# Adding the experts' rows straight into the output of a decoder layer, with the residual stored there first

### Which function is being tuned?

```python
x = x + attn(layernorm(x), ...)
x = x + xattn(ctx_768, layernorm(x), mask, ...)
x = x + ffn(layernorm(x), ...)          # the residual is added to the experts' sum

def ffn(x, w_router, w1, b1, w2, b2):   # N = 4096 tokens, E = 8, K = 2, C = 768
    gate, eidx = top_k(softmax(xf @ w_router), K)
    gate = gate / sum(gate)
    # pos: place of each choice in its expert; keep = pos < C
    expert_in = zeros((E, C, D)).at[e_flat, p_flat].add(contrib)
    h = relu(einsum('ecd,edh->ech', expert_in, w1) + b1)
    expert_out = einsum('ech,eho->eco', h, w2) + b2
    y = sum(expert_out[e_flat, p_flat] * gate * keep)
```

### Which lines change?

The tensor `resid` goes. The first program stores the residual rows into the output, and the indirect DMAs of the second program add to the output's rows. The row numbers of unfilled slots lie behind the output's last row, as they lay in the spare rows before; they are now out of bounds, which the DMA is told to pass over. The copy at the end goes, and SyncE waits for both experts' last rows to have landed instead.

```diff
-            "resid": dram("resid", (SPARE + CAP, D), F32),
...
-                        sp.dma_start(scratch["resid"][0:SPARE, :].rearrange("(b s) d -> b s d", b=B)[rows(sec.x), :, :]
-                                     .rearrange("a (t p) d -> p (a t) d", p=P), xx[:]).then_inc(x2_out.sem, 16)
+                        sp.dma_start(out[rows(sec.x), :, :].rearrange("a (t p) d -> p (a t) d", p=P), xx[:]
+                                     ).then_inc(x2_out.sem, 16)
...
-        COPIES = 8
-        total = scratch["resid"][0:SPARE, :].rearrange("(k q r) d -> k q (r d)", k=COPIES, q=16)
-        final = out.rearrange("b s d -> (b s) d").rearrange("(k q r) d -> k q (r d)", k=COPIES, q=16)
...
-            sp.wait_ge(landed[1].sem, landed[1].at(E // 2, 0))
-            for k in range(0, COPIES, 2):
-                sp.dma_start(final[k], total[k]).then_inc(out_done, 16)
-            sp.wait_ge(out_done, COPIES * 16)
+            for j in range(2):
+                sp.wait_ge(landed[j].sem, landed[j].at(E // 2, 0))
...
-            act.wait_ge(landed[1].sem, landed[1].at(E // 2, 0))
-            for k in range(1, COPIES, 2):
-                act.dma_start(final[k], total[k]).then_inc(out_done, 16)
...
                         nc.gpsimd.indirect_dma_start(
-                            scratch["resid"], bass.IndirectOffsetOnAxis(to_row[j][:, t:t + 1], 0),
-                            oe[j][:, t, :], None, bounds_check=SPARE + CAP - 1, oob_is_err=True,
+                            out.rearrange("b s d -> (b s) d"), bass.IndirectOffsetOnAxis(to_row[j][:, t:t + 1], 0),
+                            oe[j][:, t, :], None, bounds_check=SPARE - 1, oob_is_err=False,
                             compute_op=ALU.add).then_inc(added[j].sem, 16)
```

More of the change, by code:

```diff
@@ L207, in decoder, with attention_and_routing @@
             ("rank", [P, T, E], F32), ("ident", [P, P], F32))}
-        attention_and_routing(nc, a, kept, scratch)
+        attention_and_routing(nc, a, kept, scratch, out)
         experts_and_combine(nc, a, kept, scratch, out)
-def attention_and_routing(nc, a, kept, scratch):
+def attention_and_routing(nc, a, kept, scratch, out):
     with ExitStack() as ctx:
@@ L1248, in experts_and_combine @@
         landed = [C_(f"rows_landed_{i}", 1, 1) for i in range(2)]
-        spare_made, out_done = sem("spare_made"), sem("output_stored")
+        spare_made = sem("spare_made")
         b1_in, b1_turned, b1_kept = sem("b1_loaded"), sem("b1_turned"), sem("b1_kept")
         b1_here = C_("b1_copied", 2)
-        COPIES = 8
-        total = scratch["resid"][0:SPARE, :].rearrange("(k q r) d -> k q (r d)", k=COPIES, q=16)
-        final = out.rearrange("b s d -> (b s) d").rearrange("(k q r) d -> k q (r d)", k=COPIES, q=16)
         block = ctx.enter_context(nc.Block())
```

### What does the profiler show before the change?

How to read it: one execution, slowest core, us unless ns; L and a number is a source line. 1 busy time by engine, 2 the same in 40 slices (tenths; PEclk the granted TensorE clock), 3 DMA queues, 4 the chain that set the end, 5 groups by cost and what they waited for, 6 DMA issues and landing times. The chain is left out here.

```text
span 2192.1 us, 33666 instructions
## 1 busy us (share of the span) xinstructions
PE 1911.4 (87%) x11823; PEld 1088.5 (50%) x11823; DVE 1123.5 (51%) x2376; ACT 780.6 (36%) x1210; POOL 391.1 (18%) x404
## 2 busy tenths in 40 slices
PE   3489989988999899899889998989899948999995
PEld 2146335633563365335534553455346335867764
DVE  7435764586448645855584558456843631202111
ACT  1042444255324533452445343534452713032130
POOL 1003201310141024002300230023004010312303
PEclk9589999999989999999999999999999968999998
DMA  7504200610170017001700260015000003523314
GB/s 247 54 11 92 29 2 33 112 16 2 41 117 3 2 41 119 1 2 52 108 2 1 78 83 2 20 62 68 2 11 8 1 14 112 130 86 65 92 48 105
DMA packets 101569, 113.51 MB, mean 52 GB/s; under 512 B 9216, under 2 KB 96097, under 8 KB 101256
## 3 DMA queue, kind: packets, MB, share of 16 engines
q1 hardware_dynamic: 87360, 89.17, 20.1%
q0 software_dynamic: 9984, 12.77, 3.3%
q10 hardware_dynamic: 4048, 9.29, 1.2%
HBM read 75.04 MB, written 42.53 MB: 54 GB/s over the span
## 5 line engine op out<-in xcount | busy, mean ns | idle before, releaser
L602 ACT ACTIVATE pr_x<-psum,key_bias,k_inv 128x512 f32<-128x512 f32 x416 | 300.2, 774 | 294.4 <-PE psum L860 283.8
L1132 DVE TENSOR_TENSOR xn_x<-xn_x,pr_x 128x1024 f32<-128x1024 f32 x240 | 292.3, 1218 | 53.0 <-ACT pr_x L602 51.2
L860 PE MATMUL psum<-qT,xk 64*64 64x512 f32 x2176 | 300.4, 622 | 2.5 <-DVE sumT_x L1137 1.6
L872 PE MATMUL psum<-pr_x,xv 64*64 64x512 f32 x2176 | 289.9, 603 | 0.0
L1012 DVE TENSOR_REDUCE nmax<-psum 128x1 f32<-128x512 f32 (+3 forms) x512 | 222.8, 484 | 72.7 <-PE psum L728 70.3
L586 ACT ACTIVATE pr_s<-psum 128x512 f32<-128x512 f32 x320 | 174.3, 607 | 211.6 <-PE psum L728 137.9
L715 PE MATMUL psum<-k_stack,q_stack 96*128 96x512 bf16 (+3 forms) x512 | 124.7, 324 | 68.0 <-DMA k_stack<-parts 37.8
L1347 PE MATMUL psum<-w,hT 128*128 128x256 f32 x768 | 166.4, 379 | 0.0
L1335 PE MATMUL psum<-xeT,w 128*128 128x384 f32 x512 | 166.4, 487 | 0.0
L480 POOL TENSOR_TENSOR inv_r<-var_r,minus_half 128x4 f32<-128x4 f32 x8 | 8.1, 1007 | 879.0 <-DVE var_r L987 879.0
L1295 ACT ACTIVATE hT<-psum,b 128x384 f32<-128x384 f32 x128 | 74.4, 581 | 237.8 <-PE psum L1335 237.8
(11 more groups left out here) (220 smaller groups left out, 2596.1 us busy)
## 6 DMA issues: line engine op xcount, KB each, us to landing
w<-in_L_ffn_w SPq DMA_DIRECT2D x16, 1024.0 KB, 9.8
parts<-pr_s SPq DMA_DIRECT2D x48, 256.0 KB, 2.1
q_stack<-parts SPq DMA_DIRECT2D x48, 256.0 KB, 9.1
k_stack<-parts SPq DMA_DIRECT2D x48, 256.0 KB, 20.3
cb<-in_ctx SPq DMA_DIRECT2D x8, 1152.0 KB
xe<-expert_in SPq DMA_DIRECT2D x8, 792.0 KB, 6.4
expert_in<-xn_x ACTq DMA_DIRECT2D x12, 512.0 KB, 8.6
xn_s<-in_x SPq DMA_DIRECT2D x8, 512.0 KB, 3.8
```

The lines of the kernel that those rows point to most:

```text
L602: nc.scalar.activation(pr_x[:, (2 * i + hh) % NPX, :], SX(k - 2 + hh), ACT.Exp, bias=bias, scale=k_inv[:, j * XH + h:j * XH + h + 1]).then ...
L860: mm(dst[to:to + XD, :], xk[lo:lo + XD, hp, j * P + to:j * P + to + XD], qT[lo:lo + XD, hp, :], start=True, stop=True, tile_position=(lo, to),
L872: mm(SUMS[rt][to:to + XD, :], xv[lo:lo + XD, j, 2 * hp + hh, :], pr_x[lo:lo + XD, (2 * i + hh) % NPX, :], start=j == 0, stop=j == KT - 1, ...
L1132: V.tensor_tensor(added, both_heads(i - 1) if j == 1 else added, both_heads(i), ALU.add).then_inc(tiles_added.sem, 1)
```

### What were the times without the change?

| | |
|---|---|
| time, median of 3 runs | 2188.95 us (2175.69 to 2201.05) |
| time of the profiled execution | 2193.86 us |
| its span | 2192.1 us |
| TensorE busy | 1911.4 us (87%) |
| VectorE busy | 1123.5 us (51%) |
| ScalarE busy | 780.6 us (36%) |
| GpSimd busy | 391.1 us (18%) |
| mean granted TensorE clock | 0.938 |
| moved by DMA | 113.51 MB, mean 52 GB/s |

### Did it help?

About level: a run takes 0.46% less time than it did.

| | before | after |
|---|---|---|
| time, median of 22 runs each | 2192.87 us (2175.69 to 2204.0) | 2180.61 us (2166.06 to 2197.0) |
| ratio of after to before, 95% interval | | 0.9954 [0.9933, 0.9975] |
| profiled execution: time, span | 2193.86 us, 2192.1 us | 2180.02 us, 2178.3 us |
| TensorE busy | 1911.4 us | 1910.2 us |
| mean granted TensorE clock | 0.938 | 0.937 |

The ratio stands for about 10 us less: 2192.87 x 0.0046 = 10.1 us, and by the interval's ends 5.5 to 14.7 us. It is not the quotient of the two medians; that would be 0.9944, or 12.3 us less, which lies inside the interval too. The 4.22 MB less are the copy, 4.19 MB of output. The forecast was 15.6 us less.

What follows compares the result with a forecast made beforehand. The prediction took the end as bound by the residual's copy by DMA, with nothing left to hide it. From 2189.0 us it took off 15.6 us, giving 2173.4 us; it predicted 2173 us, range 2160 to 2185 us.

Steps and rivals of the forecast that it cites:

- the copy at the end: After 2176 us nothing computes; the 16.1 us left are the residual's copy into the output, all on the path, and go.
- what the end becomes: End of the span: the landing of the last added row, near 2176.15 + 0.18 us plus a few tenths; 15.6 us less.
- The store of the residual: Ahead of the expert stage, per batch element: keeps its size, 512 KB landing in 3.2 us, only to another tensor.
- An adding issue: Expert stage: the added rows keep their 48 issues of 1555 ns each; somewhat longer ones hidden but for the last pair.
- slots passed over: Indirect adds: no cost seen in dropping unfilled slots, as the other indirect store already does in 989 ns an issue.
- The way to a slower kernel: Bounds-tested adds into the output: 1 us more on each of 48 unhidden issues, 48 against 15.6 us, 2221 us; slower chance 0.04.
- Under 1%: Whole kernel: 0.7% faster, under the 1% bound; chances 0.71 within 1%, 0.25 faster by over 1%, 0.04 slower.

### Why was the prediction right in direction and range, and one term too large?

- **The main cause: the copy at the end is no longer waited for, and that is the whole gain.** The prediction said so. With the copy alone taken out of the kernel before, the ratio was 0.9932 [0.9899, 0.9965], against 0.9954 [0.9933, 0.9975] for the whole change; with a copy of the same size put back into the changed kernel it was 1.0005 [0.9965, 1.0045], so within these intervals nothing is left for the other parts of the change. From the last tick (the one-element add that GpSimd does once the last rows have landed) to the end of the span it took 15.95 and 16.14 us with the copy, 4.59 and 4.54 us without.
- **The term that was mis-sized: what the end becomes.** The prediction let the span end a few tenths of a microsecond after the last rows have landed, and so counted 15.6 us. In fact GpSimd's drain, the record at which an engine's program ends, runs for 3982 ns once its last instruction is over, and the span ends 0.2 us after the last engine's. The copy had covered it; with the copy gone it is in the open, and SyncE's last wait goes from 0.2 us to 4.1 us. The gain is 15.95 - 4.59 = 11.36 us by the traces, inside the 5.5 to 14.7 us of the ratio's interval; 15.6 us lies outside it. Two runs show the drain to be the cause: with 512 KB of copy put back the end was still 4.62 us, though SyncE waited 3.4 us for the copy, so the two ran side by side; with GpSimd's last wait left to SyncE the drain was over 2.0 us after the landing and the span ended 2.2 us after it. The records were in the trace of the kernel before, under the line at which the second program ends, but a drain does not count as busy, and while it was hidden there no wait named it. A wait did name it at the end of the first program, where it lay in the open: GpSimd's last instruction there ended at 1806.10 + 0.09 = 1806.19 us, its drain ended at 1805.9 + 5.577 = 1811.5 us, and the second program began at 1811.76 us (the three lines below are of the kernel before). The Trainium skill, page "Perfetto Trace Analysis", section "Per-instruction lifecycle: what the profiler-reported window actually captures", says that for an instruction of the sequencer alone, such as DRAIN, the profiler reports the execution and leaves the semaphore wait out. By that rule the 3982 ns are not a wait for the other engines, and the trace agrees: they are the same with 16 us of copy behind them and with nothing.

```profile
1806.10 0.09 POOL L538 MEMSET tick<- 1x1 f32 x1
1811.76 0.23 POOL L1404 MEMSET tick<- 1x1 f32 x6 [5.57 <-POOLq L213]
L213 POOLq DRAIN  x1: 5577/5577/5577, 1805.9 to 1805.9; - x1
```

- **The predicted time.** 2173 us was forecast and 2180.61 us measured, inside the range of 2160 to 2185 us. From the sum of 2173.4 us it is 7.2 us: 4.2 us from the drain (15.6 - 11.36) and 3.9 us from the starting point, since the sum began at 2189.0 us, the median of 3 runs, and the kernel before took 2192.87 us over 22; 0.9 us go the other way, as the medians lie 12.3 us apart and not 11.36. The range is 25 us wide, so that it holds the measured time does not show the 15.6 us to be right.
- **The other steps held.** The store of the residual costs the same in its new place (512 KB, 3.2 us to landing). An adding issue takes 1555 ns with slots passed over, as without. Few slots are passed over at all: the queue of the indirect DMAs has 9984 packets in both traces, and 12.75 MB instead of 12.77 MB, which by an estimate is some 20 rows of 1 KB out of 6144 slots. What many of them would cost no run shows. The way to a slower kernel, dearer issues in the add, did not come: the expert stage took 364.0 us after and 363.4 us before, in a band of 361.5 to 364.3 us over six kernels (these two, and four in which the copy was taken out, put back whole or in part, or GpSimd's last wait was left to SyncE), without regard to where the rows were added.
- **Under 1%, as forecast.** The spread of one kernel's runs (2166.06 to 2197.0 us after) is three times the gain. In the traces of the six kernels it lies mostly ahead of the change: the expert stage began at 1804.5 to 1815.9 us, though their attention stages differ at most in where the residual is stored, and the two that began earliest and latest store it in the same place. What makes it differ stays open. Two single executions, one of each kernel, could have shown 37.9 us less (2166.06 against 2204.0 us) or 21.3 us more (2197.0 against 2175.69 us).

### What carries over to other kernels?

When the last transfer of a kernel is removed, ask what the next one to finish is. Look at the records of the line where the program ends, the drains of all engines, and take the last of them as the new end, rather than the landing of the data: here 4.2 of 15.6 us stayed. Hold each drain's end against the end of the engine's last instruction, since the record can hold work that was still queued. An engine whose drain goes on long after its last instruction should not be the one that waits for the last data; let another engine wait on the DMA's semaphore, so that the drain runs beside the landing. In one trace each, the span ended 2.2 us instead of 4.3 us after SyncE's record of the landing; that is 0.1% of the time, too little for the times to show. The drain between the two programs, 5.3 us of it in the open, is a place to look next.

### What did the runs show of the hardware?

At the end of the kernel after, the records of a drain differ widely in length: GpSimd 3982 ns, TensorE 3843 ns, VectorE 477 ns, ScalarE 469 ns, SyncE 7 ns. Three of them hold work that was still queued, and are over when that is. The last instructions of these engines in the kernel after:

```profile
2165.72 0.38 PE L1338 MATMUL psum<-w,hT 128*128 128x256 f32 x1
2166.86 0.62 DVE L1388 TENSOR_SCALAR oe<-oe,gate 128x256 f32<-128x256 f32 x2
2124.70 0.58 ACT L1289 ACTIVATE hT<-psum,b 128x384 f32<-128x384 f32 x1 [0.71 <-PE psum L1326]
```

TensorE's drain ends at 2166.1 us with its last matmul (2165.72 + 0.38), VectorE's at 2167.5 us (2166.86 + 0.62) and ScalarE's at 2125.3 us (2124.70 + 0.58). GpSimd's alone goes on: it ended 4.2 to 4.3 us after its last instruction, whether the indirect DMAs that it had issued had landed before it began or landed 2.0 us before it was over. At the end of the first program it ended 5.3 us after. At the start of the kernel, with only memsets ahead of it, a drain of GpSimd took 178 ns. Both long ones follow indirect DMA issues; whether these are what makes them long, no run shows.
